# Sum loads and output stores moved to SyncE's program, and the last additions of a gated MoE layer reordered

### Which function is being tuned?

```python
def _L0_ffn_ref(x, ...):
    ...
    x = x + ctx @ wo
    h = _rms(x, w_ln2).reshape(B * S, H)
    probs = jax.nn.softmax(h @ w_router, axis=-1)
    top_w, top_i = jax.lax.top_k(probs, TOP_K)                     # 2 of 8 experts
    combine = jnp.sum(jax.nn.one_hot(top_i, N_EXP) * top_w[..., None], axis=1)
    g = jnp.einsum('th,ehi->eti', h, w_gate_e)
    u = jnp.einsum('th,ehi->eti', h, w_up_e)
    y = jnp.einsum('eti,eih->eth', jax.nn.silu(g) * u, w_down_e)
    routed = jnp.einsum('eth,te->th', y, combine)
    sh = jax.nn.silu(h @ w_sh_gate) * (h @ w_sh_up) @ w_sh_down    # shared expert
    sh = sh * jax.nn.sigmoid(h @ w_sh_eg)
    return x + (routed + sh).reshape(B, S, H)
x = x + jnp.tanh(g_ffn[0]) * _L0_ffn_ref(_layernorm(x), ...)
```

### What was edited?

Three things are done. The four loads of s_sum into the tile sums, with their wait for all 20 scatter-adds, move from GpSimd's program and queue to SyncE's, at the same place in the list of steps ("sums", right behind the rounds with the blocks). The additions are reordered: finals of batches 0 to 3 come behind all of s1, and each batch 4 to 7 gets its shared row first and its final right behind it. The stores go with "final", one for each.

```diff
@@ steps_ffn
     yield from steps_routed(s1)
     yield ("sums",)
-    yield from take(s1, len(s1) - 3)
-    for b in range(B):
+    yield from take(s1)
+    for b in range(HB):
         yield ("final", b)
-    yield from take(s1)
     for i in range(HB):
         yield ("srow", 1, i)
+        yield ("final", HB + i)
@@ sync_program
-        def store(b):
-            if b < HB:
-                sp.wait_ge(sem("dve_fin"), b + 1)
-            else:
-                sp.wait_ge(sem("dve_sr"), b + 1)
+        def load_sums():
+            sp.wait_ge(sem("dma_add"), 16 * NB)
+            for k in range(B // 2):
+                src = s_sum[k * 2 * T:(k + 1) * 2 * T, :].rearrange("(b t) d -> t b d", t=T)
+                eng.dma_start(sums[:, 2 * k:2 * k + 2, :], src).then_inc(sem(f"dma_sum{k}"), 16)
+
+        def final(b):
+            sp.wait_ge(sem("dve_fin"), b + 1)
             eng.dma_start(out[b], Z[:, b, :]).then_inc(sem("dma_out"), 16)
@@
-            elif name == "srow" and a[0] == 1:
-                if a[1] == 0:
-                    for b in range(HB):
-                        store(b)
-                store(HB + a[1])
+            elif name == "sums":
+                load_sums()
+            elif name == "final":
+                final(*a)
@@ vector_program, shared_row
             dve.wait_ge(sem("dve_route"), ROUTE["sg", h])
-            if h:
-                dve.wait_ge(sem("dve_fin"), B)
@@ vector_program, final
             dve.wait_ge(sem(f"dma_sum{b // 2}"), 16)
-            dve.wait_ge(sem("dve_zf"), B)
-            if b < HB:
-                dve.wait_ge(sem("dve_sr"), b + 1)
+            dve.wait_ge(sem("dve_sr"), b + 1)
@@ pool_program
-        def load_sums():
-            pool.wait_ge(sem("dma_add"), 16 * NB)
-            for k in range(B // 2):
-                src = s_sum[k * 2 * T:(k + 1) * 2 * T, :].rearrange("(b t) d -> t b d", t=T)
-                eng.dma_start(sums[:, 2 * k:2 * k + 2, :], src).then_inc(sem(f"dma_sum{k}"), 16)
@@
-            elif name == "sums":
-                load_sums()
```

### What did one profiled run look like?

The page is one execution under the profiler, slowest core; times in us unless marked ns, Lnnn a source line. Parts: engine busy times, 40 slices in busy tenths (PEclk is TensorE's granted clock), DMA queues, the critical chain, the costliest instruction groups (busy, mean ns, idle before and its releaser), DMA issues.

```text
span 1013.9 us, 16189 instructions
## 1 busy us (share of the span) xinstructions
PE 936.5 (92%) x5713; PEld 861.0 (85%) x5713; DVE 664.2 (66%) x1484; ACT 572.7 (56%) x1441; POOL 431.7 (43%) x412
## 2 busy tenths in 40 slices
PE   4999999999999999989799999999877989999995
PEld 4889999999989999989768777799867988888894
DVE  3557777734657776711979846476755888887853
ACT  3656766644556766633456555545335767777750
POOL 3532332346522322365755533245381455555532
PEclk9999999999999999999889999699999999989998
DMA  5762000045510000053221111032567799999975
GB/s 140 216 231 73 1 1 1 1 138 146 160 32 17 1 1 2 1 137 104 85 78 45 50 32 32 1 94 83 183 202 217 237 296 288 276 275 287 270 191 140
DMA packets 125689, 120.76 MB, mean 119 GB/s; under 512 B 12645, under 2 KB 96557, under 8 KB 125009
## 3 DMA queue, kind: packets, MB, share of 16 engines
q1 hardware_dynamic: 106510, 96.09, 30.7%
q0 software_dynamic: 5120, 10.22, 5.0%
q10 hardware_dynamic: 13978, 13.41, 4.7%
HBM read 102.16 MB, written 17.53 MB: 118 GB/s over the span
## 4 chain that ended last, share of the span: by engine, by line
PE 59%; DMA 16%; DVE 13%; issue 4%; ACT 4%; POOL 3%; SPq 1%; ACTq 0%; POOLq 0%; DVEq 0%
PE bank L1988 52%; DMA eraw<-in_L_ffn_w_down_e_dram 6%; PE bank L2115 3%; DVE we L1302 3%; DMA s_sum<-yo,target 2%; DMA raw<-in_L_xattn_Wq_dram 1%; ACT we L865 1%; PE bank L2262 1%; DMA s_rows<-HR,idx 1%; DMA eraw<-in_L_ffn_w_up_e_dram 1%; DMA raw<-in_L_ffn_w_sh_up_dram 1%; DVE PQ L1481 1%; DMA sums<-s_sum 1%; DMA eraw<-in_L_ffn_w_gate_e_dram 1%; POOL wx L1833 1%
## 5 line engine op out<-in xcount | busy, mean ns | idle before, releaser
L1862 POOL TENSOR_SCALAR SC<-SC,mx,anyv 100x361 f32<-100x361 f32 x128 | 81.6, 648 | 215.2 <-DVE mx L1415 204.1
L1845 POOL TENSOR_TENSOR we<-eraw,we 128x704 fp32r<-128x704 f32 x40 | 71.6, 1789 | 110.5 <-ACT we L865 110.4
L865 ACT ACTIVATE we<-eraw 128x704 fp32r<-128x704 f32 (+2 forms) x140 | 96.2, 718 | 31.1 <-DMA eraw<-in_L_ffn_w_down_e_dram 18.7
L1833 POOL TENSOR_TENSOR wx<-raw,wx 128x512 fp32r<-128x512 f32 x64 | 82.8, 1303 | 72.5 <-ACT wx L851 72.4
L1302 DVE TENSOR_TENSOR we<-eraw,we 128x704 fp32r<-128x704 f32 (+2 forms) x100 | 95.6, 973 | 23.7 <-ACT we L865 23.5
L1988 PE MATMUL bank<-H2h,wf 128*128 128x400 f32 x352 | 100.1, 351 | 0.0
L1833 POOL TENSOR_TENSOR wf<-raw,wf 128x512 fp32r<-128x512 f32 x54 | 73.3, 1366 | 54.4 <-ACT wf L851 54.4
L980 ACT ACTIVATE SC<-SC,mx 100x361 f32<-100x361 f32 x128 | 75.4, 593 | 27.2 <-DVE mx L1411 26.4
L851 ACT ACTIVATE wf<-raw 128x512 fp32r<-128x512 f32 x100 | 61.4, 626 | 26.3 <-DMA raw<-in_L_ffn_w_sh_down_dram 9.4
L1988 PE MATMUL bank<-XTh,wx 128*128 128x400 f32 x256 | 71.5, 352 | 3.3 <-POOL wx L1833 2.0
L1302 DVE TENSOR_TENSOR Kl<-bank,Kh 128x362 fp32r<-128x362 f32 x64 | 34.2, 534 | 60.2 <-ACT Kh L938 60.2
(11 more groups left out here) (266 smaller groups left out, 2917.5 us busy)
## 6 DMA issues: line engine op xcount, KB each, us to landing
eraw<-in_L_ffn_w_gate_e_dram SPq DMA_DIRECT2D x40, 352.0 KB, 3.8
eraw<-in_L_ffn_w_up_e_dram SPq DMA_DIRECT2D x40, 352.0 KB, 5.7
eraw<-in_L_ffn_w_down_e_dram SPq DMA_DIRECT2D x40, 256.0 KB, 6.4
raw<-in_L_xattn_Wq_dram SPq DMA_DIRECT2D x32, 256.0 KB, 3.2
raw<-in_L_xattn_Wo_dram SPq DMA_DIRECT2D x32, 256.0 KB, 2.9
raw<-in_L_ffn_w_sh_gate_dram SPq DMA_DIRECT2D x22, 256.0 KB, 3.3
raw<-in_L_ffn_w_sh_up_dram SPq DMA_DIRECT2D x22, 256.0 KB, 2.9
s_rows<-Z SPq DMA_DIRECT2D x6, 800.0 KB
```

Of the source, the lines that this page charges most:

```text
L865: eng.activation(weights("e", u)[0:rows, 0, 0:n], eraw[u % 6][0:rows, 0:n], ACT.Copy).then_inc(sem("act_e"), 1)
L1833: eng.tensor_tensor(w[:, 1, :, :], raw[plan.raw[stream, u] % 4][:, :, :], f32(w[:, 0, :, :]), ALU.subtract).then_inc(sem("pool_w"), 1)
L1845: eng.tensor_tensor(w[0:rows, 1, 0:n], eraw[u % 6][0:rows, 0:n], f32(w[0:rows, 0, 0:n]), ALU.subtract).then_inc(sem("pool_e"), 1)
L1862: eng.tensor_scalar(sc, sc, m[:, 3, h:h + 1], anyv[:, b:b + 1], ALU.mult, ALU.mult).then_inc(sem("pool_p"), 1)
```

### How fast was the old version?

| | before |
|---|---|
| time, median of 3 (lowest to highest) | 1015.86 us (1015.58 to 1019.83) |
| profiled execution, its own time | 1015.86 us |
| span in the profile | 1013.9 us |
| busy: PE, DVE, ACT, POOL | 936.5, 664.2, 572.7, 431.7 us |
| mean DMA rate | 119 GB/s |
| 980 to 1000 us: PE, DVE busy | 19.48, 4.06 us |
| 1000 to 1014 us: PE, DVE busy | 1.95, 7.11 us |

### What happened to the run time?

The edit cost 0.94% of the run time.

| | before | changed |
|---|---|---|
| median (lowest to highest) | 1019.59 us (1013.27 to 1023.84) | 1027.34 us (1020.36 to 1033.94) |
| ratio to before, 95% interval | 1 | 1.0094 (1.0065 to 1.0121) |
| profiled execution, its own time | 1015.86 us | 1027.2 us |
| its span | 1013.9 us | 1025.4 us |

The kernel became slower by about 0.9%. Single executions differ by 1.0% (before) and 1.3% (changed) from the quickest to the slowest, and the profiled execution of before is among the quick ones: its first indirect store of token rows (s_rows) starts at 734.2 us, in the five other traces of this study at 738.8 to 739.7.

A forecast was written before the change was run, and what follows sets the result against it. The prediction took the end to be bound by TensorE's last down tile, its weights held behind the sums: 9 us idleness plus 3 us slow clock minus 3.8 us saved, 8 us more, hence 1024 us, range 1018 to 1030.

The forecast's parts named there:

- That the last down tile's weights are held: SyncE at "sums": 31 of 34 units requested; last three queue at about 995.5 us behind the wait, against 984.60 before.
- How long TensorE idles: Before the last down tile: TensorE idle 9 us, starting near 1002.5 us instead of 993.5, behind 1.6 MB of sums.
- the split: Splitting one weight unit ahead of the last down tile: about 1.4 us, added to the 6.4 us of sums.
- The DMA rate: Sums ahead of the last weight units: 1.6 MB at 255 GB/s, taking 6.4 us.
- The clock: Last down tile on TensorE: 6.0 us at full clock; a granted clock lowered by the stall adds an estimated 3 us.
- What follows the last Y: VectorE at the end: four shared rows and four finals left, ending at 1005.9 instead of 1009.69 us, 3.8 us saved.
- The sum: End of the kernel: store at 1022 us, 8 us more than before; 1024 us predicted, slower by 0.8%.
- The strongest way to the other side: Weights pass the sums and TensorE keeps its clock, or no hold: 3.8 us saved, 1012 us; same 0.20, faster 0.04.

### Why was the prediction right in its direction and off in its terms?

**The main cause.** The kernel became slower, 1027.34 us against 1019.59 us, ratio 1.0094 (1.0065 to 1.0121), because the four loads of the sums went into SyncE's program ahead of the last three weight units of the shared expert. SyncE works through its program in order. Its wait for the twentieth scatter-add now stands in front of these requests, and 1.6 MB of sums stand in front of their data. With nothing changed but these three requests placed ahead of the wait, the kernel took 1014.9 us, 0.9979 of before (0.9948 to 1.001).

**That the last down tile's weights are held (right).** The prediction counted that 31 of 34 weight units are requested when SyncE reaches the wait, and that the last three, a whole output tile, come behind it. (25 groups taken and seven ahead, as it put it, would make 32; a step's requests are made before the step is counted, so 31 it is.) In the trace after, two down weights are requested at 970.27 and the last three from 993.14 on, behind the sums; before, the last one was requested at 984.60. The Trainium skill, "DMA: Bandwidth & Descriptors", section "Anatomy of one DMA — SWDGE (gpsimd) path", says that DMA engines do not wait on semaphores, but that the issuing sequencer does; the trace agrees, as no load left SyncE from 971.4 to 991.5 us, 20 us in which the kernel before had requested all three units.

**How long TensorE idles (the step that failed: 9 us forecast, 12.84 us measured).** The prediction put 1.6 MB of sums at 255 GB/s, 6.4 us, in front of the first weight unit. That load took 11.9 us from its request to its landing. In these 11.9 us the DMA moved 192 GB/s, 2.28 MB, nearly all of the 2.36 MB of sums and weights, and the three units landed close together, 11.4 to 12.1 us behind their requests. So the first one came not when the sums were through, but with the last of everything. The packets in the trace show how: the three units are 1408 packets of 512 bytes, of which 528, exactly 6 in 16, start between 996.06 and 1000.86 us, beside the packets of the sums. Then no weight packet starts for 1.2 us, and the other 880 follow from 1002.10 us on, when 767 of the 800 packets of the sums have started. With the old order and the sums on SyncE it is the same: 528 by 1000.00 us, the other 880 from 1001.27 on. With the three units ahead of the sums, still behind the wait, the first landed in 2.89 us and TensorE started the tile 4.3 us behind the scatter-add instead of 15.0. The hold is thus the smaller part, 4.3 us, and the queueing 10.7 us.

Counted from the landing of the twentieth scatter-add the error is larger: TensorE was forecast to start the tile 8.7 us behind it, and did so 15.0 us behind it. 5.5 of the 6.3 us are this load. The other 0.8 is a slip in the sum: a request at 995.5 us, 6.4 us of sums and 1.4 us for the split make 1003.3, not 1002.5. That the idleness itself is off by 3.8 us only is luck: in this execution the tile before was multiplied until 2.2 us after the landing, where the forecast had it end 0.3 us ahead.

**The DMA rate.** With only sums under way (the kernel with the weights requested ahead of the wait) the DMA moved 217 to 223 GB/s at a share of 0.58 to 0.65. The 255 GB/s of the prediction came from a stretch with other loads, at a share of 1.03. The Trainium skill, "DMA: Bandwidth & Descriptors", section "Why a DMA increments its semaphore by 16 and not by 1", says that a DMA from SyncE's queue runs on the largest number of engines up to 16 that divides its slowest dimension, and gives 10 engines for 100 partitions and 16 for 128. The sums have 100 partitions, and 10 of 16 is 0.625; the weights have 128. The trace agrees with the share, and with the packets: 6 in 16 of the weights' start beside the sums, the other 10 in 16 behind them. Which engine moved a packet is not in the trace.

**The clock (3 us forecast, 2.7 us measured).** The granted clock fell to 0.50 (1.2 GHz) while TensorE was idle from 993.6 to 1006.5 us. The tile then took 8.66 us against 6.0 before (the distance of the last two Y copies), and the clock was back at 1.00 from 1012 us on, for its last 3 us. After the shorter gap of 5.0 us, with the weights behind the wait but ahead of the sums, the tile took 7.8 us.

**What follows the last Y (3.8 us saved by forecast, 4.1 us measured, but not by the new order).** The prediction let VectorE end 3.8 us sooner behind the last Y, as it no longer waits for sums there before it adds the shared rows. From the copy of the last Y to the end of the span it was 14.4 us before and 10.2 after. VectorE's share of that went from 10.2 to 7.0 us, 3.2 less. The other 1.0 us lies between VectorE's last addition and the end of the last store (4.2 before, 3.2 after); why it is shorter was not tried. The new order is not what saved them in the changed kernel: with the sums on SyncE and the old order, all eight finals were done while TensorE was late, and only 8.1 us followed the last Y. The new order pays while TensorE is on time: 11.4 us with the sums left to GpSimd, 10.4 with the sums on SyncE and the weights requested ahead of the wait.

**The sum.** In the two profiled executions: 12.84 of idleness + 2.7 of slow clock - 4.1 saved = 11.4 us, against a measured 1025.4 - 1013.9 = 11.5 us. The prediction had 9 + 3 - 3.8 = 8 us and said 1024 us; by the medians the loss was 7.8 us, by the ratio 9.6 us. The nearness of 8 and 7.8 is luck. From the landing of the twentieth scatter-add to the end of the span the loss is 33.9 - 20.1 = 13.8 us. But in the traces of the two kernels with a late tile that scatter-add starts 247.0 and 247.5 us behind the first indirect store of token rows, in the four others 252.1 to 254.7 us, and that hides 5 us or more. The lead is not the hold's doing. It is there at the twelfth scatter-add (179.5 and 178.3 us against 181.9 to 186.6), some 50 us before SyncE stops at the wait, and the kernel whose weights are held but go ahead of the sums does not have it. Whether it is chance, or belongs to these two programs, stays open with one trace of each.

**The strongest way to the other side.** It was that the weights pass the sums in the queues, or are not held, and the saving stands. In the changed kernel the weights were held; 528 of their 1408 packets did pass sums, but a unit counts only when its last packet has landed, and TensorE lost its clock. With the three requests put ahead of the wait, the stretch from the last Y to the end took 10.4 us, but the whole kernel's ratio, 0.9979, can be told neither from 1 nor from the forecast saving of 0.4%.

### What carries over to other kernels?

A wait and a large load put into a queue's program delay everything that the same program requests later, so look at what stands behind the new place: here three weight requests, whose data are needed at once, came behind a wait and behind 1.6 MB that nobody needed so early. Put the urgent requests ahead of the wait; where they can't be, put them ahead of the bulk loads, which gave back 10.7 of 15.0 us here. A reordering of the last additions is worth what the trace shows behind the last product, and only if that product isn't moved by the same change: here the order that saved 3 us with TensorE on time cost 2 us with TensorE late.

### What did the runs show of the hardware?

The four loads of the sums, 400 KB each to 100 partitions, moved data at 217 to 223 GB/s at a DMA share of 0.58 to 0.65 from SyncE's queue. The share was 0.79 to 0.99 while the first packets of weights for 128 partitions moved beside them, and 0.63 to 0.66 at the end of that stretch. Of the 1408 weight packets 528 (6 in 16) started while the sums were moving and the rest only as the sums ran out, in both kernels that queue them so. The three weight loads landed 11.4 to 12.1 us behind their requests in the changed kernel and 10.0 to 10.6 us with the old order, where the same loads ahead of the sums needed 2.9 to 4.5 us.
